# Cross-attention with a quantised FFN, on one core: VectorE's order in the head, and the second batch's layernorm on ScalarE

**Profile.** The page is one execution under the profiler, slowest core; times in us unless marked ns, Lnnn a source line. Parts: engine busy times, 40 slices in busy tenths (PEclk is TensorE's granted clock), DMA queues, the critical chain, the costliest instruction groups (busy, mean ns, idle before and its releaser), DMA issues.

```text
span 922.7 us, 20331 instructions
## 1 busy us (share of the span) xinstructions
PE 886.3 (96%) x6822; PEld 709.0 (77%) x6822; DVE 714.4 (77%) x1881; ACT 620.3 (67%) x1126; POOL 534.2 (58%) x501
## 2 busy tenths in 40 slices
PE   7889999999999999999999999999889999999997
PEld 6667777777777877778777767777568888888886
DVE  6877777667767767867776678999489999889984
ACT  3677777777777777777767777787755555555542
POOL 3987966876776786777769557875112222222222
PEclk9999999999999999999999999999999999999999
DMA  5676425243443433434244243600000000000000
GB/s 178 181 220 198 127 52 147 85 102 96 102 128 74 122 104 72 127 100 121 63 122 118 49 133 94 168 22 2 2 0 13 18 21 19 17 17 18 18 18 28
DMA packets 50412, 76.11 MB, mean 82 GB/s; under 512 B 5072, under 2 KB 21840, under 8 KB 50320
## 3 DMA queue, kind: packets, MB, share of 16 engines
q1 hardware_dynamic: 50192, 74.80, 29.8%
q10 hardware_dynamic: 128, 0.13, 0.1%
HBM read 45.16 MB, written 29.36 MB: 81 GB/s over the span
## 4 chain that ended last, share of the span: by engine, by line
PE 80%; issue 6%; ACT 6%; DVE 4%; POOL 2%; DMA 2%; SPq 1%; DVEq 0%; ACTq 0%
PE psum L1304 25%; PE psum L1451 12%; PE psum L1405 11%; PE psum L1689 9%; PE psum L1672 4%; PE psum L1674 4%; PE psum L1673 4%; PE psum L1326 3%; PE psum L1366 3%; ACT att L802 2%; DVE att L1163 2%; PE psum L1332 1%; PE psum L1343 1%; ACT att L809 1%; ACT att L753 1%
## 5 line engine op out<-in xcount | busy, mean ns | idle before, releaser
L1163 DVE CUSTOM_DVE_ANT_0 att<-psum,att 128x512 f32<-128x512 f32 x512 | 341.4, 686 | 142.6 <-PE psum L1405 140.8
L646 POOL TENSOR_TENSOR att<-att,neg_max 128x512 f32<-128x512 f32 x308 | 322.5, 1058 | 162.8 <-DVE neg_max L1163 160.5
L1304 PE MATMUL psum<-ident,att 128*128 128x128 f32 x2576 | 377.7, 274 | 19.8 <-ACT att L802 8.0
L802 ACT ACTIVATE att<-psum 128x512 f32<-128x512 f32 x512 | 297.9, 599 | 116.2 <-PE psum L1304 112.0
L1304 PEld LDWEIGHTS psum<-ident,att 128*128 128x128 f32 x2576 | 308.3, 140 | 87.3 <-ACT att L802 30.2
L1405 PE MATMUL psum<-stack 128*128 128x512 f32 x512 | 248.4, 486 | 3.4 <-DVE neg_max L1163 2.6
L727 POOL TENSOR_TENSOR att<-att 128x704 f32<-128x704 f32 x32 | 61.9, 1933 | 163.0 <-DVE att L1282 163.0
L809 ACT ACTIVATE att<-att,neg_max 128x512 f32<-128x512 f32 x204 | 147.2, 722 | 4.7 <-DVE neg_max L1163 4.7
L1405 PEld LDWEIGHTS psum<-stack 128*128 128x128 f32 x512 | 96.8, 189 | 36.6 <-issue 25.7
L1451 PE MATMUL psum<-att 128*32 128x256 f32 x2048 | 123.8, 382 | 0.0
L1689 PE MATMUL psum<-att 128*128 128x256 f32 x384 | 91.7, 380 | 2.7 <-ACT att L946 2.7
(11 more groups left out here) (123 smaller groups left out, 1103.4 us busy)
## 6 DMA issues: line engine op xcount, KB each, us to landing
stack<-qk_planes SPq DMA_DIRECT2D x124, 192.0 KB, 3.9
qk_planes<-q_hl SPq DMA_DIRECT2D x48, 256.0 KB
qk_planes<-k_hl SPq DMA_DIRECT2D x48, 256.0 KB
att<-in_fside_1xSxS_dram SPq DMA_DIRECT2D x32, 256.0 KB, 2.7
att<-in_ctx_dram SPq DMA_DIRECT2D x8, 512.0 KB, 7.5
out_dram<-att SPq DMA_DIRECT2D x32, 128.0 KB, 1.7
x<-in_x_dram SPq DMA_DIRECT2D x1, 2560.0 KB, 13.9
x<-in_x_dram SPq DMA_DIRECT2D x3, 512.0 KB, 6.2
```

What stands on the lines that cost most here:

```text
L646: pool.tensor_tensor(prob[:, slot, :], prob[:, slot, :], neg_max[:, slot:slot + 1].to_broadcast([P, S]), ALU.subtract).then_inc(less_pool, 1)
L802: act.activation(probT[:, u % 2, 2 * kk + r, :, (tt % 2) * P:(tt % 2 + 1) * P], src.rearrange("p (c t) -> p c t", c=SC), ACT.Exp, scale=1. ...
L1163: dve.tensor_tensor_reduce(out=prob[:, slot, :], in0=ps_score[:, SCORE_BANK[2 * S_ + r], :], in1=bias_m[:, tt, :], scale=-1.0, scalar=BIG, ...
L1304: return pe.transpose(out_, in_, ident[:, :])
```

**Old kernel.**

| | before |
|---|---|
| median of 3 executions | 923.84 us (923.11 to 927.22) |
| profiled execution | 924.68 us |
| span in its profile | 922.7 us |
| mean granted TensorE clock | 0.998 |
| TensorE busy | 886.3 us (96%) |
| VectorE busy | 714.4 us (77%) |
| ScalarE busy | 620.3 us (67%) |
| GpSimd busy | 534.2 us (58%) |

**Computes.**

```python
def _layernorm(x, axis=-1, eps=1e-05):
    m = jnp.mean(x, axis=axis, keepdims=True)
    v = jnp.var(x, axis=axis, keepdims=True)
    return (x - m) / jnp.sqrt(v + eps)

# _L0_xattn_ref, query = _layernorm(x), key = value = ctx_1024
q = (query @ w_q.T + b_q).reshape(B, T, H, D)
k = (key @ w_k.T + b_k).reshape(B, S, H, D)
v = (value @ w_v.T + b_v).reshape(B, S, H, D)
scores = jnp.einsum('bthd,bshd->bhts', q * SCALING, k)
scores = scores + attn_bias[None]
scores = jnp.where(key_padding_mask[:, None, None, :], NEG_INF, scores)
attn = jax.nn.softmax(scores, axis=-1)
out = jnp.einsum('bhts,bshd->bthd', attn, v).reshape(B, T, E)
return out @ out_proj_w.T + out_proj_b

# the whole
x = x + _L0_xattn_ref(_layernorm(x), ctx_1024, ctx_1024, fside_1xSxS2_0, mask_BxS2_bk0, ...)
x = x + _L0_ffn_ref(_layernorm(x), L0_ffn_w_gate, L0_ffn_w_up, L0_ffn_w_down)
```

**Change tried.** In the head, VectorE makes `w_kv_low` and its copies into `w_first_k` ahead of the bias of k, and TensorE runs seven more transposes after the two bias matmuls. For the second batch, VectorE no longer computes `xn`; it makes the negated mean once, and ScalarE writes `xn` in two passes a tile (add the negated mean, then scale), one tile in each of steps 1 to 4.

```diff
--- before.py
+++ after.py
@@ -140,6 +140,7 @@
 
 
         row_is = sb("row_is", [P, 4])
+        neg_mean = sb("neg_mean", [P, NT])
         k_low_row, k_sign = row_is[:, 1:2], sb("k_sign", [P, 1])
         b_k4, b_k4_low = sb("b_k4", [P, 2]), sb("b_k4_low", [P, 2])
         stats = sb("stats", [P, NT, 6])
@@ -265,6 +266,7 @@
         stacked = [sem(f"stacked{i}") for i in range(SLOTS)]
         stack_zero, stack_zero2 = sem("stack_zero"), sem("stack_zero2")
         first_in = [sem(f"first_in{i}") for i in range(2)]
+        xc_step, neg_mean_ready = sem("xc_step"), sem("neg_mean_ready")
         sel_made, wf_high, wf_low = sem("sel_made"), sem("wf_high"), sem("wf_low")
         rows_step, bk_made, bk_ready = sem("rows_step"), sem("bk_made"), sem("bk_ready")
         kp_ready, kp_high, kp_rest, kp_stacked = sem("kp_ready"), sem("kp_high"), sem("kp_rest"), sem("kp_stacked")
@@ -849,6 +851,17 @@
             act.activation(w_outT.rearrange("p c e -> p (c e)"), psum[:, 3, :], ACT.Copy).then_inc(woT_taken, 1)
             take_q(1, 1, M0)
 
+            def normalise_x(bp, tt):
+
+
+                if tt == 0:
+                    act.wait_ge(neg_mean_ready, 1)
+                    act.wait_ge(rstd_ready, bp + 1)
+                    act.wait_ge(tx_ready, 2 * bp)
+                act.activation(xn[:, tt, :], x1[:, bp * NT + tt, :], ACT.Identity, bias=neg_mean[:, tt:tt + 1]).then_inc(xc_step, 1)
+                act.wait_ge(xc_step, tt + 1)
+                act.activation(xn[:, tt, :], xn[:, tt, :], ACT.Copy, scale=rstd[:, tt:tt + 1]).then_inc(xn_ready, 1)
+
             def step(b, S_):
                 first, last = is_first(b), is_last(b)
                 drain = b == B
@@ -894,6 +907,8 @@
                 m, o, s1 = place(b, S_ - 1)
                 if exists(m) and by_act(m, s1, 1):
                     less_max(m, s1, 1)
+                if first and S_ in (1, 2, 3, 4):
+                    normalise_x(1, S_ - 1)
                 if late:
                     exp_tile(n, s, 1)
 
@@ -1115,10 +1130,6 @@
             layernorm_apply(0, (0, 1, 2, 3))
             dve.wait_ge(small_in, 48)
             dve.tensor_scalar(b_q4[:, :], b_qk[:, 0:EC], SCALE, None, ALU.mult).then_inc(bq_ready, 1)
-            dve.wait_ge(bk_made, 1)
-            dve.tensor_copy(b_k4[:, :], psum[:, 2, 0:2])
-            dve.wait_ge(rows_step, 3)
-            dve.tensor_scalar(b_k4_low[:, :], psum[:, 2, 0:2], k_low_row, None, ALU.mult).then_inc(bk_ready, 1)
             for c in range(EC):
                 dve.wait_ge(wk_high, c + 1)
                 dve.tensor_tensor(w_kv_low[:, c, 0:E], psum[:, c, E:2 * E], w_kv_high[:, c, 0:E].bitcast(F32), ALU.subtract).then_inc(wk_low, 1)
@@ -1127,6 +1138,10 @@
                 for c in range(EC):
                     last = dve.tensor_copy(in_rows(w_first_k[:, 1, kk, c, :]), stack_rows(w_kv_low[:, c, 0:P].bitcast(F32), kk))
                 last.then_inc(wf_low, 1)
+            dve.wait_ge(bk_made, 1)
+            dve.tensor_copy(b_k4[:, :], psum[:, 2, 0:2])
+            dve.wait_ge(rows_step, 3)
+            dve.tensor_scalar(b_k4_low[:, :], psum[:, 2, 0:2], k_low_row, None, ALU.mult).then_inc(bk_ready, 1)
             dve.memset(stack[:, 2, :, :, :].bitcast(F32), 0.0).then_inc(stack_zero2, 1)
             def stack_k(kk, bank):
 
@@ -1142,6 +1157,8 @@
             layernorm_stats(1, (0, 1))
             stack_k(1, psum[:, 2, :])
             layernorm_stats(1, (2, 3))
+            dve.wait_ge(meanvar_ready, 2 * NT)
+            dve.tensor_scalar(neg_mean[:, :], mean_var[:, :, 0], -1.0, None, ALU.mult).then_inc(neg_mean_ready, 1)
             high_k(0)
             dve.wait_ge(wv_high, 1)
             dve.tensor_tensor(w_kv_low[:, :, E:2 * E], psum[:, 7, :].rearrange("p (c e) -> p c e", c=EC),
@@ -1190,8 +1207,6 @@
                     if S_ == 29 and not last:
                         high_q(2 * b + 3)
                     less_scores(b, S_, 1)
-                    if first and S_ in (2, 3, 4):
-                        layernorm_apply(1, ((0,), (1,), (2, 3))[S_ - 2])
                     if S_ in (10, 12) and not last:
                         low_tc(b + 1, S_ // 12, M1)
                     if has_next2(b):
@@ -1616,6 +1631,7 @@
             for kk in range(2):
                 last = pe.matmul(psum[:, 2, kk:kk + 1], sel[:, kk, :], b_qk[:, EC:EC + 1], start=True, stop=True)
             last.then_inc(bk_made, 1)
+            keep_busy(7, psum[:, 6, :])
 
             pe.wait_ge(wk_low, 2)
             pe.wait_ge(tc_low, 2)
```

**Effect.** Change in run time: -0.38%.

| | before | after |
|---|---|---|
| median | 923.84 us | 920.80 us |
| lowest to highest | 922.48 to 927.22 (11 executions) | 920.48 to 921.46 (11 executions) |
| span of the profiled execution | 922.7 us | 918.7 us |

The ratio after to before is 0.9962, with a 95% interval of 0.9952 to 0.9973: 3.0 us less by the medians. The spread shrank as well, and that belongs to the explanation.

A forecast was written before the change was run, and what follows sets the result against it. TensorE, 96% busy, was taken to set the pace, so time is won only where it waits or runs slow. 0.8 + 1.2 + 1.5 = 3.5 us off 923.84 gave 920.3 us, range 918.0 to 923.3 us.

The forecast's parts named there:

- the earlier start in the head: Head: with VectorE's copies before k's bias, less the seven transposes' time, the first quad's matmuls start 0.8 us earlier.
- the clock: After TensorE's idle stretch in the head: granted clock 0.72 over six us costs 1.7 us; closing the gap returns 1.2 us.
- the relief of VectorE: First steps: VectorE loses four passes, ScalarE gains eight mostly in its waits; of TensorE's about 2 us idle, 1.5 us won.
- can carry the lead to the end: After step 5: TensorE, nearly full, keeps the lead won in the first steps to the end; supports counting 1.5 us.
- The way to the other side: Clock falls anyway, and ScalarE's passes in steps 2 to 4 delay exponentials: 2.3 - 0.8 us added, 925.3 us.

**Why the prediction was right, and where its parts were off.**

The forecast was 920.3 us (918.0 to 923.3), and the kernel took 920.80 us. The whole came out nearly right from three terms: the earlier start in the head was right, the clock was right in cause and in size but not in kind, and the relief of VectorE was too large. Most of what this last term did bring came from places that the prediction did not look at, so that the nearness of the sum is in part luck.

**The main cause of the outcome.** Three gains of about equal size make the 3 us. VectorE's new order in the head starts TensorE earlier (0.80 us: 922.73 to 921.93 us between executions at full clock, with the new order and the seven transposes alone). Moving the second batch's x from VectorE to ScalarE gives 1.00 us (922.73 to 921.73 us, with that part alone; three executions), of which about 0.25 us is the shorter wait for x. And the kernel no longer loses TensorE's clock. Before, 17 of 34 executions lost some of it: 16 took 924.51 us in the median instead of 922.73, and one 926.26. After, none of 11 lost any. The mean of all 34 is 923.68 us, so that loss was 0.95 us on average. At full clock alone the change is worth 922.73 - 920.80 = 1.93 us, close to the sum of its two parts; with the 0.95 us that is 2.9 us.

**The earlier start in the head, forecast at 0.8 us: right.** The argument was that VectorE waited 1.45 us for the bias matmuls with work at hand that needed only ScalarE, and that the seven added transposes would use up half of what the new order wins. The new order with the transposes gave 0.80 us. In the traces the first quad's matmuls begin 1.17 us earlier, 0.23 us of which was there before the changed lines. The new order without the transposes gave 0.86 us more (921.07 us at full clock): the transposes are pure cost there, since nothing is left to fill. Whether they could be dropped from the whole change as well was not measured.

**The clock, forecast at 1.2 us: right in cause, wrong in kind.** The prediction read 0.72 of full clock over six us in one trace and took it for a property of the kernel. It is one of two outcomes. After TensorE's idle 1.53 us the granted clock fell to 0.50 of full, which is 1.2 GHz instead of 2.4, in the traced execution; it came back near 18 us, and the fall cost TensorE 1.63 us (the first quad's k and q matmuls began 2.07 and 2.57 us apart from what follows them, against 1.47 and 1.54 us after). Filling the stretch with fourteen transposes and changing nothing else kept the clock at 1.00 there. That the idle stretch is the cause is shown by the timed executions together with it: with the gap open (the kernel before, and the one with ScalarE's part alone) 26 of 46 lost clock, and those at a mean clock of 0.998 were 1.74 and 1.78 us behind the full-clock ones; with the gap closed or filled (four kernels, 41 executions) none was over 0.94 us behind the full-clock median of its kernel. But half of the executions of before never fell, so the 1.6 us count for half. The page "TensorE: Matmul & The Clock Gate" of the Trainium skill, section "What's actually happening", says that a gate lets through half of the pulses when the engine was idle and all when it was busy, and that its window runs free and does not start with the kernel. The first agrees with the 0.50 and 1.00 here, and the second fits that the same program falls in one execution and not in the next, though no run here shows the monitor itself. The term had 1.2 us and measured 0.95.

The prediction also missed that the clock had a second place to fall. With the new order and the transposes alone TensorE waited 1.81 us for x near 33 us, and in the traced execution the clock went to 0.50 there: the lead over the kernel before dropped from 2.65 to 1.40 us within four score tiles. ScalarE's part takes that long wait apart into 0.49, 0.79 and 0.15 us. With the gap in the head closed or filled and x still on VectorE 10 of 30 executions lost clock (4 of 11, 4 of 9 and 2 of 10), 0.3 to 0.6 us by the medians; with both parts none of 11 did. These counts suggest that the second part guards the clock as well, and do not show it: which stretch fell in each timed execution was not traced, and with ScalarE's part alone 2 of 12 executions had a mean clock of 0.996, which one fall in the head (0.998) does not explain.

**VectorE relieved in the first steps, forecast at 1.5 us: too large at 1.00 us, and only a quarter of that on the path that was argued.** TensorE's wait for x was taken to be a gain of nearly 2 us, with ScalarE's passes hidden in its own waits. With ScalarE's part alone the lead over the kernel before grew only 0.74 us by the 13th score tile, for two reasons. A pass took 0.50 us, not 0.38 (that figure was read from ScalarE's copies out of PSUM in the head), so that the eight took 4 us and not 3; and the exponentials behind them held TensorE for 0.48 and 0.80 us. ScalarE's room had been read between 35 and 40 us (2.49 of 5 us busy), but the passes run earlier (22.79 to 32.20 us in the kernel after), and between 30 and 35 us ScalarE was busy 3.50 of 5 us before the change. Then 0.5 us went at the 17th tile, the first of the second quad, which waits for a transfer whose start the head sets and which this part does not bring forward. That left about 0.24 us of what was argued. This step of the prediction, that TensorE "can carry the lead to the end", failed: it looked at the engines up to 40 us and named the transfers without pricing them.

A second piece came from a stretch that the prediction did not look at: 0.54 us between the 29th and the 33rd tile. There, in its step 13, VectorE casts q (`high_q`) while GpSimd takes maxima off. Timeline of VectorE, GpSimd and TensorE in the kernel with the head's new order alone, then in the kernel after:

```profile
51.56 2.20 DVE L1010 CAST q_hl<-att 128x512 fp32r<-128x512 f32 x1
...
50.45 3.03 POOL L646 TENSOR_TENSOR att<-att,neg_max 128x512 f32<-128x512 f32 x3
53.85 1.28 POOL L619 TENSOR_TENSOR q_hl<-att,q_hl 128x512 fp32r<-128x512 f32 x1 [0.36 <-DVE q_hl L1010]
...
54.43 0.50 PE L1405 MATMUL psum<-stack 128*128 128x512 f32 x1 [0.28 <-DVE neg_max L1163]
```

```profile
52.39 0.42 DVE L1025 CAST q_hl<-att 128x512 fp32r<-128x512 f32 x1
...
50.45 3.26 POOL L648 TENSOR_TENSOR att<-att,neg_max 128x512 f32<-128x512 f32 x3
53.67 1.29 POOL L621 TENSOR_TENSOR q_hl<-att,q_hl 128x512 fp32r<-128x512 f32 x1
...
54.81 0.40 PE L1420 MATMUL psum<-stack 128*128 128x512 f32 x1
```

In the first kernel the cast lasts 2.20 us and ends 0.28 us after the last of three GpSimd passes, VectorE's next row maximum comes late, and the 31st score tile waits 0.28 us for it. In the second the cast slips in between two passes in 0.42 us, and that tile waits for nothing. In all six traces the two go together: where the cast took 2.20 us (the kernel before, the new order without transposes, fourteen transposes without the new order) no lead was won at this point, and where it took 0.42 or 0.55 us (the whole change, the new order with seven transposes, ScalarE's part alone) it was 0.5 us. "SBUF — State Buffer" of the Trainium skill, section "Who interferes with whom", says that VectorE and GpSimd share a pair of ports, that a cast can take it, and that whoever issues first holds it for the whole instruction while the other is fully blocked. The trace agrees that one blocks the other, with 2.20 us against 0.42 us. A lock of one instruction does not account for the 2.20 us, though: the slow cast was issued 0.11 us into the second GpSimd pass and did not end until after the third, so it was held through two. It is a gain by position: no one put it there, and the next edit of the head can lose it. What it is worth was read from traces and was not tested by moving the cast alone.

A third piece has nothing to do with the layernorm. From the last score tile to the end of the span the kernel with ScalarE's part alone gains 0.76 us and the kernel after 0.79 us, and the three kernels without that part gain 0.01 us or less: the FFN's 512-column matmuls for gate and up took 413 and 392 ns instead of 416 and 394, in lines that no edit touches. Against it, these two kernels spend about 0.35 us more outside the profiled span (time less span is 2.31 to 2.43 us, against 1.94 to 2.07 us in the others). The cause of both is open. By the traces ScalarE's part is thus worth 0.24 + 0.54 + 0.76 - 0.35 = 1.19 us, near the 1.00 us between the full-clock medians. The shares are estimates, as each trace holds one execution.

**The way to the other side, 925.3 us.** It held that the clock falls all the same, and that three pairs of ScalarE's passes stand ahead of exponentials that TensorE waits for. Its second half was real, but in the kernel after the waits behind exponentials were 1.28 us where 2.3 us were feared, and they took the place of a wait of 1.80 us. Its first half did not occur in any of 11 executions.

**What to carry to other kernels.**

- When the executions of one kernel fall into groups by their granted clock, compare the groups of one clock first, and count the members second. ScalarE's part alone measured a ratio of 0.9998 over all executions, and was worth 1.0 us among those at full clock and among those that had lost it once.
- Reorder before filling: VectorE's new order alone closed TensorE's gap and kept the clock in its traced head, and transposes that fill a gap that is closed already cost their own time, 0.7 us here.
- A wait taken away early is worth what is left of it at the next transfer or fixed meeting point. Follow the lead tile by tile to there before adding it to the sum.
- Follow the lead past the part that was changed, to the end of the span and of the time. Here 0.76 us came in the FFN and 0.35 us went outside the span, and the change was in neither.

**What the runs showed of the hardware.**

- TensorE's clock can fall after a short wait, and the wait then costs about twice. After 1.53 us of idleness in the head and, in another kernel, 1.81 us near 33 us the granted clock went to 0.50 for some three us. The fall in the head cost 1.6 us in the trace and 1.8 us in the timed executions; the one near 33 us took 1.25 us of the lead, and that execution ended 0.9 us behind the full-clock ones of its kernel. Idle stretches of the same length also passed without a fall: the kernel before waited 1.80 us for x at full clock.
- The same program on the same chip falls in some executions and not in others (17, 16 and 1 of 34 at a mean clock of 1.0, 0.998 and 0.996), 1.8 us apart.
- VectorE's cast of 128x512 took 0.42 us free. Beside GpSimd passes in a row it took 1.20 us where it got in after one of them (at 31.54 us in the kernel after), and 2.20 us where it was held through two.
- ScalarE took 0.50 us for 128x256 numbers from SBUF with a bias or scale for each row, and 0.38 us for a plain copy of as many from PSUM.
- The FFN's matmuls of 512 columns took 416 and 394 ns in the four kernels without ScalarE's part and 413 and 392 ns in the two with it, though their lines are the same; the cause is open.
